# Rounding the query weights' product ahead of two expert weights, and loading the shared experts' weights ahead of the later tokens

**Profiler page.** The page is one execution under the profiler, slowest core; times in us unless marked ns, Lnnn a source line. Parts: engine busy times, 40 slices in busy tenths (PEclk is TensorE's granted clock), DMA queues, the critical chain, the costliest instruction groups (busy, mean ns, idle before and its releaser), DMA issues.

```text
span 229.1 us, 5042 instructions
## 1 busy us (share of the span) xinstructions
PE 200.9 (88%) x1370; PEld 171.3 (75%) x1370; DVE 154.6 (67%) x588; ACT 143.5 (63%) x356; POOL 130.4 (57%) x156
## 2 busy tenths in 40 slices
PE   6767789977978999899898939999999999998973
PEld 2555677875767878777467838999989999997751
DVE  2736658363998589866959942866576666665982
ACT  2445695679578665653995210688878888887310
POOL 4749979237935722672377750077757677777300
PEclk9997999999999999999999997999999999999999
DMA  6984556413992710149032226466756645439595
GB/s 212 345 225 139 158 157 173 137 56 84 256 315 88 287 48 3 69 101 378 9 109 76 94 95 171 105 171 182 206 156 191 185 136 157 138 93 390 169 317 178
DMA packets 32042, 37.55 MB, mean 164 GB/s; under 512 B 3964, under 2 KB 28432, under 8 KB 31504
## 3 DMA queue, kind: packets, MB, share of 16 engines
q1 hardware_dynamic: 25760, 24.61, 37.5%
q0 software_dynamic: 3792, 8.43, 10.1%
q10 hardware_dynamic: 2464, 4.19, 5.3%
HBM read 22.49 MB, written 16.70 MB: 171 GB/s over the span
## 4 chain that ended last, share of the span: by engine, by line
PE 40%; DVE 23%; issue 10%; DMA 9%; ACT 8%; SPq 4%; POOL 4%; POOLq 0%; DVEq 0%; ACTq 0%
PE bank L291 11%; PE bank L293 10%; PE bank L292 10%; DMA expert_out<-y_sb,dest 3%; PE bank L1369 3%; POOL expert_out L528 3%; DMA behind_tiles<-expert_out 3%; DVE pT L790 3%; DMA w_raw<-in_L_ffn_wd_s_dram 3%; ACT w_hi L539 2%; PE bank L1393 2%; SPq L337 2%; ACT xn L553 2%; DVE qT L790 1%; DVE nbias L942 1%
## 5 line engine op out<-in xcount | busy, mean ns | idle before, releaser
L528 POOL DMA_INDIRECT expert_out<-y_sb,dest x47 | 46.7, 994 | 32.6 <-issue 18.4
L790 DVE TENSOR_TENSOR gT_lo<-bank,gT_hi 128x256 fp32r<-128x256 f32 x47 | 19.9, 424 | 19.2 <-ACT gT_hi L713 19.1
L291 PE MATMUL bank<-w_hi,gT_lo 128*128 x94 | 30.2, 321 | 0.0
L490 POOL DMA_INDIRECT expert_rows<-rows,slot_u x24 | 24.1, 1002 | 9.3 <-issue 7.5
L293 PE MATMUL bank<-w_hi,gT_hi 128*128 x94 | 26.4, 281 | 0.0
L292 PE MATMUL bank<-w_lo,gT_hi 128*128 x94 | 26.3, 280 | 0.0
L713 ACT ACTIVATE gT_hi<-bank 128x256 fp32r<-128x256 f32 x47 | 17.6, 377 | 11.0 <-PE bank L1369 11.0
L727 ACT ACTIVATE y_sb<-bank,gate 128x256 f32<-128x256 f32 x47 | 22.3, 474 | 1.9 <-PE bank L293 0.5
L470 POOL TENSOR_TENSOR w_lo<-w_raw,w_hi 128x768 fp32r<-128x768 f32 x10 | 18.2, 1835 | 6.5 <-ACT w_hi L539 6.5
L717 ACT ACTIVATE sg<-bank 128x128 f32<-128x128 f32 x47 | 13.0, 277 | 9.2 <-PE bank L293 9.2
L470 POOL TENSOR_TENSOR w_lo<-rows,w_hi 128x768 fp32r<-128x768 f32 x8 | 14.7, 1840 | 7.0 <-ACT w_hi L539 7.0
(11 more groups left out here) (239 smaller groups left out, 683.5 us busy)
## 6 DMA issues: line engine op xcount, KB each, us to landing
ring<-expert_rows SPq DMA_DIRECT2D x47, 129.0 KB, 2.3
expert_rows<-padding SPq DMA_DIRECT2D x1, 2064.0 KB, 10.1
res<-in_L_attn_x_dram SPq DMA_DIRECT2D x4, 512.0 KB, 6.9
x2T_kept<-x2T SPq DMA_DIRECT2D x2, 1024.0 KB, 7.9
out_dram<-res ACTq DMA_DIRECT2D x8, 256.0 KB, 2.5
behind_tiles<-expert_out SPq DMA_DIRECT2D x3, 512.0 KB, 5.2
rows<-in_L_ffn_wg_dram SPq DMA_DIRECT2D x8, 128.0 KB, 2.2
rows<-in_L_ffn_wu_dram SPq DMA_DIRECT2D x8, 128.0 KB, 2.5
```

The source lines that it names most:

```text
L291: pe.matmul(acc, lo, rhi, start=first, stop=False)
L490: g.indirect_dma_start(expert_rows, bass.IndirectOffsetOnAxis(slot_u[:, b // (B - 1), c, t:t + 1], 0), rows_of[b][:, c, t, :], None).then_ ...
L528: g.indirect_dma_start(expert_out, bass.IndirectOffsetOnAxis(dest[:, k:k + 1], 0), y_sb[:, k, :], None, bounds_check=RESULTS - 1, oob_is_e ...
L790: return v.tensor_tensor(dst, src, hi.bitcast(F32), ALU.subtract)
```

**Old kernel.**

| what | before |
|---|---|
| measured time, median (range) | 229.94 us (227.29 to 233.6) |
| profiled execution: its own time, span | 230.88 us, 229.1 us |
| busy TensorE / VectorE / ScalarE / GpSimd | 88% / 67% / 63% / 57% of the span |
| matmuls of the query and key weights' product (L1141) | from 10.28 us, for 1.99 us |
| batch 0's tokens rounded and their lo part taken | 10.82 us and 11.65 us |
| matmuls of batch 0's values | 11.92 us to 15.14 us |
| routed experts' pipeline | about 142 us to 212 us |

**Task.**

```
x = x + attn(layernorm(x), Wq, Wk, Wv)
    # q, k, v = x @ Wq, x @ Wk, x @ Wv
    # causal softmax(q k^T / 16) v
x = x + ffn(layernorm(x), centroids, gate_bias, wg_s, wu_s, wd_s, wg, wu, wd)
    # shared = 0.1 * (silu(x @ wg_s) * (x @ wu_s)) @ wd_s
    # affinity = sigmoid(x @ centroids^T); the two experts with the highest affinity + gate_bias
    # routed = sum over these two of weight * (silu(x @ wg[e]) * (x @ wu[e])) @ wd[e]
    # return shared + routed
```

**Patch.** On ScalarE, only weights 0 are rounded ahead of the weights' product; weights 1 follow after the rounded centroids, weights 2 after batch 0's values, and weights 3 join 4 and 5 after the queries. On SyncE, the loads of weights 0, of the centroids and of weights 1 now stand in this order ahead of the loads of the tokens of batches 1 to 3; before, the centroids and the tokens came first.

```diff
@@ SyncE @@
             sp.dma_start(wv_raw, Wv.rearrange("(c p) n -> p c n", p=P)).then_inc(ld_wv, 16)
-            sp.dma_start(cen_raw, centroids).then_inc(ld_cen, 16)
...
+            load_weights(0)
+            sp.dma_start(cen_raw, centroids).then_inc(ld_cen, 16)
+            load_weights(1)
             for b in range(1, B):
                 load_x(b)
-            load_weights(0)
-            load_weights(1)
             sp.dma_start(bias_all[:], gate_bias.rearrange("(a e) -> a e", a=1).broadcast_to([P, E])).then_inc(ld_bias, 16)
@@ ScalarE, in a batch @@
                 if first:
+                    weights_hi(1)
                     values(0)
                     values(1)
-                    weights_hi(3)
+                    weights_hi(2)
                     queries(0)
                     queries(1)
-                    weights_hi(4, 5)
+                    weights_hi(3, 4, 5)
@@ ScalarE, ahead of the batches @@
             transposed(0, pe_xT, a_xT, xT_hi, 6, None, 0)
-            weights_hi(0, 1)
+            weights_hi(0)
             act.wait_ge(a_done, 1)
             a.activation(a_hi[:].rearrange("p c n -> p (c n)"), bank[:, 2, :], ACT.Copy, scale=SCALE).then_inc(a_hi_done, 1)
             act.wait_ge(cenT, 1)
             a.activation(cen_hi[:], bank[:, 3, 0:KC * E].rearrange("p (c e) -> p c e", c=KC),
                          ACT.Copy).then_inc(cen_hi_done, 1)
-            weights_hi(2)
             over_batches(batch)
```

**Forecast.** The prediction took TensorE's wait for the weights' product as the bound: 2.6 us of wait and 1.5 us of clock make 4.1 us, of which 3.7 us are kept; 229.94 - 3.7 = 226.2 us, range 223.9 to 229.6.

**After the run.** The edit saved 0.84% of the run time.

| what | before | after |
|---|---|---|
| measured time, median | 229.50 us | 227.38 us |
| range | 227.29 to 233.6 us | 225.15 to 230.06 us |
| ratio, 95% interval | | 0.9916 (0.9892 to 0.994) |
| profiled execution: its own time, span | 230.88 us, 229.1 us | 225.15 us, 223.4 us |

The change saves about 1.9 us (229.5 x 0.0084). The two profiled executions are 5.7 us apart, three times as much, so the pair of traces alone misleads.

A forecast was written before the change was run, and what follows sets the result against it.

The forecast's parts named there:

- TensorE's wait ahead of batch 0's queries goes: Ahead of batch 0's queries: almost all of TensorE's 2.6 us wait for the weights' product goes.
- The clock: In batch 0's queries: granted clock 0.58 for 3.6 us; 1.5 us more saved if the drop goes with the wait.
- Later tokens would hold up VectorE: On VectorE: batch 1's tokens land about 12.3 us, statistics end near 14.1 us, the product's lo part near 14.8 us.
- the way to a slower kernel: Batch 1's tokens land after 16 us and VectorE holds the lo part: ends at 231.5 us, chance of slower 0.05.
- What is lost on the way to batch 1: After the queries: GpSimd starts only about 3 us earlier, ScalarE rounds once more (0.85 us); 3.7 of 4.1 us kept.
- Everything later shifts along: The rest of the kernel is ordered by waits and should shift with the 3.7 us, to 226.2 us.

**Why the prediction was right in its direction and about twice too large in its sum.**

The prediction was 226.2 us, 3.7 us less than the 229.94 us of three executions of the kernel before; over twenty that kernel took 229.50 us. The changed kernel took 227.38 us, by the ratio 1.9 us less (0.9916, 0.9892 to 0.994).

**The main cause of the gain.** Two paths lead to batch 1, and the change moves both. One is batch 0's attention: ScalarE's rounding of the weights' product no longer stands behind late loads, which brings batch 0's first scores from 21.04 to 19.41 us (in a second traced execution of each kernel). The other is GpSimd's chain: it takes the lo part of each expert's weights, only then is their raw buffer loaded again, and ScalarE rounds the weights of these later loads ahead of batch 1's tokens. Weights 0 now land before ScalarE is free, so that GpSimd starts this chain at 12.65 instead of 13.97 us. Each half of the change by itself gave nothing that stands clear of the noise: with ScalarE's order alone the ratio was 1.002 (0.9986 to 1.0055), although the first scores came at 19.73 us; with the loads alone it was 0.9997 (0.9949 to 1.0045), as ScalarE then stood 3.79 us for weights 2 ahead of the finished values. With one more lo part of 1.86 us ahead of GpSimd's chain, and nothing else touched, the full change lost its whole gain (ratio 1.0017, 0.9977 to 1.0057). With the queries held back by 0.9 us instead, batch 1 came 0.65 us later; the time, 0.995 (0.991 to 0.9991), does not tell that from no loss.

**TensorE's wait ahead of batch 0's queries goes.** Right in kind, too large in size. The prediction took 2.6 us from one execution, in which weights 0 and 1 were rounded from 14.13 and 15.46 us. In a second execution of the same kernel they were rounded from 13.04 and 14.33 us, and the idle was 1.53 us. After the change it is gone in both traces.

**The clock.** This is the step that failed. The prediction added 1.5 us for a granted clock of 0.58 in the queries. That drop was in the first trace of before only; in the second the clock was 1.00 behind an idle of 1.53 us. Where it was, its size was about right: from the start of the queries to the first scores it took 5.99 us in the first trace and 4.42 us in the second. Extra matmuls that kept TensorE busy in that wait gained nothing (1.0025, 0.9983 to 1.0067), which leaves 0.4 us at most. The drop is a cost of some executions and does not belong in full into the sum for a median.

**Later tokens would hold up VectorE.** VectorE takes batch 1's statistics ahead of the product's lo part, and the change puts six loads ahead of these tokens. The prediction had batch 1's tokens at about 12.3 us and the product's lo part near 14.1 to 14.8 us. With the full change they were there by 11.63 us and the lo part started at 13.36 us; with the loads alone VectorE waited 0.78 us, till 12.35 us, and the lo part started at 14.09 us. Harmless either way, and so was the way to a slower kernel that rested on it.

**What is lost on the way to batch 1.** The prediction subtracted 0.4 us, because GpSimd was busy 6.22 of 6.30 us and ScalarE had one more rounding ahead of the exponentials, but took GpSimd's work as a loss beside the gain. It is a second limit: with ScalarE's order alone the scores came 1.3 us sooner, and batch 1's first query rounding stayed at 36.65 us (36.57 us in the second trace of before). Only with the chain's earlier start does the gain get through. In the second traces the scores gain 1.6 us and batch 1's first query rounding 1.4 us (36.57 to 35.18 us). The rest goes at one place, which the prediction did not have: a VectorE instruction on 4 numbers a partition lasts 1.63 us beside GpSimd's lo part and holds the attention up. The page "GPSIMD Engine Reference" of the Trainium skill, section "Elementwise — side-by-side cycle accounting", says that two-input elementwise work runs on GpSimd at about 2.6 cycles an element where VectorE needs about one. By its 1.2 GHz that makes an estimate of 1.66 us for the 768 elements of a lo part; the trace has 1.83 us.

**Everything later shifts along.** Right. In the second traces the 1.4 us at batch 1 are still 1.4 us at the shared experts' activations near 125 us and 1.3 us in the span (225.9 and 224.6 us).

**From 1.3 us in that pair of traces to 1.9 us in the measured times.** The span and mean granted clock are on record for 87 executions of the kernel before and 30 of the changed one. Where that clock was 0.989 or more, the median span was 226.4 us before (45 executions) and 225.2 us after (19), 1.2 us less. Where it was lower, it was 228.4 us before (42) and 225.8 us after (11), 2.6 us less. So about half of the executions of the kernel before have the lower mean clock, as its first trace (0.985), and the change saves more in these. The executions come from several chips, so this shows a share and a size, and no cause.

**What stays open.** The mean clock does not tell where in an execution the clock was low, and how often the loads land late was not measured. What makes the clock fall behind one idle and not behind another is open as well.

**What to carry to other kernels.**

When a wait goes, ask what else arrives at the same place just behind it: here a chain of buffers (load, hi part, lo part, load again) on engines beside the critical path took back every us that was won on the critical path alone. Move the start of that chain together with the work on the path, or neither pays. And take the size of a wait for a load, and of a clock drop behind an idle, from more than one execution before it goes into a sum.

**What the runs showed of the hardware that was not expected.**

- The same idle of TensorE does not always lower its clock. Ahead of the last shared products TensorE idles about 3.5 us in both traces of the changed kernel: in one the granted clock then fell to 0.66 over 133 to 137 us, in the other it stayed at 1.00, and the first routed tile came 1.2 us earlier. The page "TensorE: Matmul & The Clock Gate" of the Trainium skill, section "What's actually happening", says of a kernel's start that how many matmuls run at the low clock differs from one run of a kernel to the next. These two traces show such a difference far behind the start.
- In the opening burst of loads the same 128 KB transfers were ready for ScalarE 1.1 us apart in two executions of one kernel (14.13 and 13.04 us). The changed order, which waits for neither of the two shared halves' weights, gave first scores within 0.04 us of each other.
- A small VectorE instruction can last as long as a lo part of GpSimd. VectorE's `shift` (128x4 elements, two inputs) took 0.15 us in the two traces where no lo part was running when it started, and 0.57 to 1.82 us in the eight traces where one was; in these eight it ended within 0.02 us of the lo part's end (24.44 and 24.43 us in the first trace of the changed kernel). It cost about 0.25 us there, as the attention stood behind it.
